# Attention scores formed a second time, transposed, in place of transposing probabilities, with eight PSUM banks dealt from a table

## The chip, the core and the metric

The program runs on one NeuronCore of a Trainium2 chip, as one launch. Its time is the device time of that core in microseconds, the median of several executions. The profile is one further execution, recorded by the hardware profiler. The engines are named as the profile does: PE is TensorE (PEld its loading of weights), DVE is VectorE, ACT is ScalarE, POOL is GpSimd, and SP is SyncE, which issues most DMAs.

## What is computed

The reference is one decoder layer on 8 sequences (batches) of 112 tokens of width 256, all in float32: a self attention with one head, a cross attention with 16 heads of width 16 on 375 context rows, a second self attention with 16 heads, a dense feed-forward, and last a mixture of eight experts in which every token takes one.

```python
x = _layernorm(x + _L0_attn_ref(x, ...))
# inside _L0_xattn_ref
ca = _mha(input_tensor, ctx_tensor, ctx_attn_mask, cq_w, cq_b, ck_w, ck_b, cv_w, cv_b)
x = _self_output(ca, input_tensor, co_w, co_b, co_g, co_be)
sa = _mha(x, x, None, sq_w, sq_b, sk_w, sk_b, sv_w, sv_b)
x = _self_output(sa, x, so_w, so_b, so_g, so_be)
inter = jax.nn.gelu(x @ fi_w + fi_b, approximate=False)
x = _self_output(inter, x, fo_w, fo_b, fo_g, fo_be)
# inside _mha, 16 heads of width 16
scores = jnp.einsum('bqhd,bkhd->bhqk', q, k) / np.sqrt(D // H).astype(np.float32)
scores = scores + mask
probs = jax.nn.softmax(scores, axis=-1)
out = jnp.einsum('bhqk,bkhd->bqhd', probs, v)
# inside _L0_ffn_ref
expert = jnp.argmax(scores, axis=1)
out = alpha * y + (1.0 - alpha) * feats
```

## The kernel before

Every engine walks the same list of steps, `STEPS`, that a string of words, `ORDER`, spells out: a word is a stage, and the n-th time it stands there it is that stage's n-th piece. An engine does its own part of each step, in that order, and waits on semaphores for the others. So the string alone sets in what order each engine meets the work. The first attention's stages begin with a (aqk, as, at, av, ay, ab, ax), the cross attention's with c, the second self attention's with s, the feed-forward's are f1 and f2, and zf, zx, sc, rk, al route the tokens to experts and scatter them by DMA. "first" are the first-layer products of experts 0 and 1 that are already done inside the list; the remaining experts follow as a plain loop.

The 16 heads of a batch are worked in four groups of four (`HG`), so cross and self attention have 32 groups each; self attention runs 8 groups behind (`LAG`). A head has only 16 of the 128 rows; the four heads of a group lie on four strips of 32 rows, and each strip also holds 16 rows of another head, which are zero in the query (`qzC`, `qzS`). A group passes through these steps:

- qk (L695 cross, L701 self): eight products, four on the row strips at a time, into the four score banks.
- cm (L1064): for each head one pass of DVE adds the mask, negates, copies to SBUF and keeps the maximum; sm (L1070): one maximum for the four self heads.
- ACT takes the exponential of each head with its own maximum as bias and sums the row (L1311, L1322).
- ct and st (L711): PE transposes the probabilities, 12 blocks of 112x125 and 4 of 112x112 a group, into one of two bank_pt; ACT copies them out (L1331).
- cn, sn (L995) and pr (L718): the sums' reciprocals are spread by POOL, transposed by PE, and copied by ACT.
- pv (L733): for two groups (a half batch of cross and one of self), products of values and transposed probabilities, on four column strips; DVE multiplies by the reciprocals (L989).

The projections between them are ck and cv (keys and values of the context), cq, sqk, sv, and cy, sy with their norms. DVE takes ck (L1046), cq and sqk (L957), av (L971), ax (L1030), cx and sx (L1040) out of PSUM. PSUM has four score banks, two bank_pt and two bank_out; the last two kinds go round in turn:

```python
def out_slot(n):
    if n >= RO:
        pe.wait_ge(out_free, n - RO + 1)
    return out_bank[n % RO]
```

The mask is loaded by SP as rows for all 112 partitions; SP's next mask waits until the masked scores of the batch before are done.

## Time and profile before

| what | value |
|---|---|
| median of 3 executions | 390.45 us (389.74 to 390.95) |
| the profiled execution, from its first to its last instruction | 392.0 us |
| PE busy | 378.6 us, 97% |
| DVE busy | 255.9 us, 65% |
| ACT busy | 245.1 us, 63% |
| POOL busy | 128.2 us, 33% |
| DMA moved | 48.89 MB, 125 GB/s on average |

The profiled execution stands 1.55 us above the median. The profile's busy time is the union of an engine's instructions; a matmul's length in it holds the way through the array too, so that neighbours overlap, and what one costs in a row is read from the distance between starts. A float32 product is recorded as two matmuls, a transpose as one.

### The profile page before, as it was taken

Reading aid. Unit: us, or ns where it says so; the run is one execution under the profiler, and the core shown is the slowest. Engines: PE = TensorE matmul, PEld = TensorE weight load, DVE = VectorE, ACT = ScalarE, POOL = GpSimd, SP = SyncE. Lnnn points to the kernel's source line nnn. Section 1 sums busy time; section 2 is a strip of 40 time slices with the busy share of each in tenths; the row PEclk is TensorE's granted clock in tenths of the full one; section 3 lists DMA queues with packets and bytes.
Section 4 is the critical chain, followed back from the end, with each engine's and each line's share of the span. In section 5 each row is a group of like instructions: output and inputs, shape, how many; then the busy total and the mean of one; then the engine's idle time right before and its main releaser. Section 6 shows DMA issues by size and latency. Waiting matters only on the chain.

```text
span 392.0 us, 10254 instructions
## 1 busy us (share of the span) xinstructions
PE 378.6 (97%) x3630; PEld 321.0 (82%) x3630; DVE 255.9 (65%) x883; ACT 245.1 (63%) x821; POOL 128.2 (33%) x257
## 2 busy tenths in 40 slices
PE   8999999999999999999999999999999999989992
PEld 8876887888878888888888888878889998979671
DVE  5468787788767778688687944555868765224431
ACT  1107767998887988998989899599422252222230
POOL 5231315115024032133130404314646456622331
PEclk9999999999999999999999999999999999989997
DMA  7981170200403112052000003783000459999100
GB/s 214 305 268 41 26 215 35 85 2 1 125 1 85 43 41 79 18 215 95 14 2 3 13 3 129 316 321 133 16 25 29 150 173 391 424 424 421 63 14 32
DMA packets 14278, 48.89 MB, mean 125 GB/s; under 512 B 2048, under 2 KB 8672, under 8 KB 12304
## 3 DMA queue, kind: packets, MB, share of 16 engines
q1 hardware_dynamic: 12256, 35.58, 26.9%
q0 software_dynamic: 1824, 12.35, 7.7%
q8 instruction: 31, 0.51, 0.5%
q10 hardware_dynamic: 144, 0.26, 0.2%
q14 instruction: 23, 0.19, 0.2%
HBM read 41.44 MB, written 4.91 MB: 118 GB/s over the span
## 4 chain that ended last, share of the span: by engine, by line
PE 85%; ACT 6%; DMA 5%; DVE 2%; issue 1%; POOL 1%; POOLq 0%; DVEq 0%; ACTq 0%
PE bank_pt L711 14%; PE bank_out L546 12%; PE bank_scores L695 7%; PE bank_out L733 6%; PE bank_out L571 6%; PE bank_out L532 6%; PE bank_out L539 5%; PE bank_out L757 5%; PE bank_scores L560 5%; DMA arena<-x_slots 5%; PE bank_pt L747 4%; PE bank_out L600 3%; ACT arena L1322 2%; PE bank_scores L701 2%; ACT L1322 1%
## 5 line engine op out<-in xcount | busy, mean ns | idle before, releaser
L1311 ACT ACTIVATE arena<-arena,negmaxc 112x375 f32<-112x375 f32 x128 | 77.1, 607 | 19.4 <-DVE negmaxc L1064 19.0
L1064 DVE CUSTOM_DVE_ANT_0 arena<-bank_scores,arena 112x375 f32<-112x375 f32 x128 | 65.6, 541 | 17.2 <-PE bank_scores L701 12.1
L1331 ACT ACTIVATE arena<-bank_pt 125x448 f32<-125x448 f32 (+1 forms) x128 | 65.3, 543 | 15.3 <-PE bank_pt L711 11.2
L711 PE MATMUL bank_pt<-ident,arena 112*125 112x112 f32 (+1 forms) x512 | 70.0, 271 | 0.0
L711 PEld LDWEIGHTS bank_pt<-ident,arena 112*125 112x125 f32 (+1 forms) x512 | 62.8, 175 | 7.1 <-issue 0.9
L546 PE MATMUL bank_out<-arena 128*112 128x256 f32 (+1 forms) x224 | 57.8, 383 | 0.0
L1322 ACT ACTIVATE arena<-bank_scores,negmaxs 112x112 f32<-112x112 f32 x128 | 43.7, 358 | 1.1 <-DVE negmaxs L1070 0.3
L1377 ACT ACTIVATE arena<-bank_scores,consts 128x128 f32<-128x128 f32 x64 | 18.2, 369 | 40.1 <-PE bank_scores L560 40.1
L546 PEld LDWEIGHTS bank_out<-arena 128*112 128x112 f32 (+1 forms) x224 | 37.0, 181 | 7.2 <-issue 1.8
L1432 POOL TENSOR_TENSOR vareps<-meanvar,scal 112x1 f32<-112x1 f32 (+1 forms) x47 | 9.4, 200 | 99.8 <-DVE meanvar L935 91.8
L560 PE MATMUL bank_scores<-arena 128*128 128x128 f32 x256 | 30.4, 276 | 0.9 <-issue 0.9
L560 PEld LDWEIGHTS bank_scores<-arena 128*128 128x128 f32 x256 | 29.6, 192 | 1.7 <-issue 1.5
L571 PE MATMUL bank_out<-arena 128*128 128x256 f32 x128 | 30.5, 395 | 0.0
L695 PE MATMUL bank_scores<-arena 32*112 32x375 f32 x256 | 28.8, 518 | 0.3
L1435 POOL TENSOR_TENSOR rstd<-vareps,scal 112x1 f32<-112x1 f32 (+1 forms) x47 | 26.6, 566 | 3.7
L571 PEld LDWEIGHTS bank_out<-arena 128*128 128x128 f32 x128 | 25.0, 199 | 3.4
L733 PE MATMUL bank_out<-arena 125*32 125x112 f32 (+1 forms) x1024 | 27.4, 260 | 0.0
L747 PE MATMUL bank_pt<-arena 128*128 128x256 f32 (+1 forms) x128 | 26.7, 357 | 0.0
L1322 ACT ACTIVATION_READ_ACCUMULATOR arena<-bank_scores,negmaxs 112x1 f32 x128 | 26.7, 208 | 0.0
L757 PE MATMUL bank_out<-arena 128*128 128x256 f32 x112 | 25.6, 382 | 0.4 <-ACT arena L1355 0.4
L733 PEld LDWEIGHTS bank_out<-arena 125*32 125x32 f32 (+1 forms) x1024 | 24.1, 109 | 2.1 <-issue 0.7
L1311 ACT ACTIVATION_READ_ACCUMULATOR arena<-arena,negmaxc 112x1 f32 x128 | 25.1, 196 | 0.0
(193 smaller groups left out, 660.2 us busy)
## 6 DMA issues: line engine op xcount, KB each, us to landing
arena<-moe SPq DMA_DIRECT2D x8, 2048.0 KB, 11.4
arena<-ctxT SPq DMA_DIRECT2D x8, 375.0 KB, 3.7
arena<-mask SPq DMA_DIRECT2D x8, 164.1 KB, 3.4
x_slots<-arena SPq DMA_DIRECT2D x8, 130.0 KB, 2.4
arena<-x_slots SPq DMA_DIRECT2D x8, 130.0 KB, 5.7
arena<-weights SPq DMA_DIRECT2D x2, 512.0 KB, 6.9
arena<-rows SPq DMA_DIRECT2D x1, 1024.0 KB, 13.6
arena<-weights SPq DMA_DIRECT2D x1, 1024.0 KB, 6.2
```

What stands on the lines that cost most here:

```text
L546: last = mm(dst[0:rows, 0:D], src[:, k], w[:, k], start=k == 0, stop=k == C - 1)
L560: last = mm(bank[2 * (t % 2) + f // 4][:, f % 4 * 128:(f % 4 + 1) * 128], w1[:, c, f * 128:(f + 1) * 128], xsT[:, t % 2, c], start=c == 0, ...
L571: last = mm(bank[6 + t % 2][:, 0:D], hidT[:, t % 2, f], w2[:, f], start=f == 0, stop=f == FC - 1)
L695: last = mm(score_bank[j][0:S, 0:KX], qzC[at, u % 2, m, p], keysT[at, u % 2, m], start=True, stop=True)
L711: last = nc.tensor.transpose(dst[0:kp, j * S:(j + 1) * S], probs[0:S, (n % 2) * HG + j, c * kp:(c + 1) * kp], ident[0:S, 0:S])
L733: last = mm(dst[32 * j:32 * j + 32, at:at + S], v[:, c, cols:cols + 32], probsT[0:kp, (2 * h + p) % RT, c, j * S:(j + 1) * S], start=p == ...
L747: last = mm(dst[:, at * n:(at + 1) * n], fi_sb[:, k, f * 128:(f + 1) * 128], x3T[:, k, blocks[0] * BLOCK:blocks[0] * BLOCK + n], start=k = ...
L757: last = mm(dst[:, 0:D], hiddenT[:, f, at], fo_sb[:, f], start=f == 0, stop=f == FC - 1)
L1064: v.tensor_tensor_reduce(out=probsC[0:S, i % (2 * HG)], in0=score_bank[j][0:S, 0:KX], in1=masks[0:S, u % 2], scale=-1.0, scalar=3.0e38, op ...
L1311: a.activation(probsC[0:S, i % (2 * HG)], probsC[0:S, i % (2 * HG)], ACT.Exp, bias=negmax["c"][0:S, u, at:at + 1], scale=-1.0, accum_out=s ...
L1322: a.activation(probsS[0:S, (i % 2) * HG + j], score_bank[j][0:S, SELF_AT:SELF_AT + S], ACT.Exp, bias=negmax["s"][0:S, u, at:at + 1], accum ...
L1331: a.activation(probsT[0:kp, n % RT, c], pt_bank[PT[stage, i] % RP][0:kp, 0:HG * S], ACT.Copy).then_inc(pt_free, 1)
```

## The change

- The probabilities are not transposed any more. qk still forms the scores with a query per row, but only their maxima are taken from it: cm is now two passes of DVE per visit (one per pair of banks), each with one maximum for cross (2x375 elements) and one for self (2x112), negated. sh transposes the maxima of two groups on PE (32 transposes in all, as pr had), and DVE adds them into rows of the queries `qz` that were zero; the keys hold a one in that row, and in another row the mask. tk then forms the scores again with keys and query changed over: 12 cross and 4 self products a group, a key per row, already less their maximum and masked. ex takes one exponential per pair of banks, straight into `probsT`. The values hold columns of ones, so that pv gives the sums too; there is no sum by ACT, and cn, sn, pr, ct and st are gone.
- pv's result is split by head rows with two multiply-adds, a shuffle, a reciprocal and a product on DVE and one copy on ACT.
- ck, av, ax, cx and sx are taken out by ACT instead of DVE; ck writes the keys twice (one copy per parity of the heads), and ACT's queue issues two DMAs per batch that write the mask into the keys' rows. PE waits for these before a batch's first qk.
- All eight banks are one pool. `deal_banks` walks the list of steps once and gives each step the bank (a visit of qk or tk: two pairs) that was free the longest; PE waits for the reader of the work that held it.
- `ORDER` is new. Among other things f1 begins after 26 qk visits where it began after 34, four of the 16 "first" stand ahead of the last sc, and 19 tk stand directly beside a qk.
- At the start DVE clears its maxima and a strip of seven banks, and PE's first product waits for that.

```diff
-    "aqk*2 as aqk at aw as av*2 as at ay ck*2 ab cv as ax at av cq aqk cm*2 qk cm at cm ck as ay qk cm*2 av cv ab ct cm ct cm cv ax ct "
+    "aqk*2 as aw av at as av ay aqk ck at ab ax as ck cq at cv av as ay cv qk cm ay cm ck aqk qk ab cm av cm ax qk cm*2 cq ck sh as qk cm at "
...
+BY_ACT = ("as", "at", "av", "ax", "ck", "cx", "sx", "zx", "f1")
...
+def deal_banks():
...
+        for k in range(OUT_STAGES.get(stage[0], 0)):
+            n = OUT[stage] + k
+            b = min(range(BANKS) if tile_after is None else LAST_BANKS, key=age)
+            slot_bank[n], slot_after[n] = b, reader[b]
+            free_at[b], reader[b] = at[stage], ("slot", n)
+        if stage in VISIT:
+            assert tile_after is None
+            halves = min((max(age(y), age(y + 1)), max(age(x), age(x + 1)), x, y) for x in range(BANKS - 1) for y in range(BANKS - 1)
+                         if abs(x - y) > 1 and max(age(x), age(x + 1)) <= max(age(y), age(y + 1)))[2:]
...
+            pe.wait_ge(score_cleared, 1)
...
-                            last = mm(score_bank[j][0:S, 0:KX], qzC[at, u % 2, m, p], keysT[at, u % 2, m], start=True, stop=True)
+                            last = mm(strips[j][0:S, 0:KX], qz[at, 0, u % 2, m, p], keysT[at, u % 2, m, p], start=True, stop=True)
...
-                    for j in range(HG):
-                        last = nc.tensor.transpose(dst[0:kp, j * S:(j + 1) * S],
-                                                   probs[0:S, (n % 2) * HG + j, c * kp:(c + 1) * kp], ident[0:S, 0:S])
...
+                elif stage == "sh":
+                    pe.wait_ge(negmax_ready, MAXED["cm", 4 * i + 3] + 1)
+                    dst = out_slot(slot)
+                    for kind, h in halves(i):
+                        last = nc.tensor.transpose(dst[:, kind * S:(kind + 1) * S], negmax[0:S, i % 2, kind], ident[0:S, 0:S])
+                    last.then_inc(out_full, 1)
+                elif stage == "tk":
+                    pe.wait_ge(*out_read("sh", i // 2))
+                    strips = score_strips(VISIT[stage, i])
+                    if i < GROUPS:
+                        u, g, m, p = group(i)
+                        for c in range(KC):
+                            for j in range(HG):
+                                at = slice(32 * j, 32 * j + 32)
+                                last = mm(strips[j][0:KP, c * S:(c + 1) * S], keysT[at, u % 2, m, p, c * KP:(c + 1) * KP], qz[at, 0, u % 2, m, p],
+                                          start=True, stop=True)
+                    if i >= LAG:
+                        u, g, m, p = group(i - LAG)
+                        for j in range(HG):
+                            at = slice(32 * j, 32 * j + 32)
+                            last = mm(strips[j][0:S, EXP_AT:EXP_AT + S], KTs[at, u % 2, m, p], qz[at, 1, u % 2, m, p], start=True, stop=True)
+                    last.then_inc(score_full, 1)
...
+            v.memset(negmax.rearrange("p r k n -> p (r k n)"), 0.0).then_inc(setup_dve, 1)
+            v.memset(banks[96:128, 0:BANKS - 1, EXP_AT:EXP_AT + S], 0.0).then_inc(score_cleared, 1)
...
+                elif stage == "sh":
...
+                    for p in range(2):
+                        to = qz[:, ks, i // C % 2, i % C, p]
+                        last = v.scalar_tensor_tensor(to, src[:, ks], hmask[:, 1 - p:2 - p], to, ALU.mult, ALU.add)
...
+                    link(v.scalar_tensor_tensor(row_sums[:, ks], src[:, ks, 1], hmask[:, 0:1], lower_heads[:, i % 2, ks, 0], ALU.mult, ALU.add))
+                    v.scalar_tensor_tensor(head_rows[:, ks], src[:, ks, 0], hmask[:, 0:1], lower_heads[:, i % 2, ks, 1], ALU.mult, ALU.add)\
+                        .then_inc(dve_read, 1)
+                    linked()
+                    link(v.stream_shuffle(head_sums[:, ks], row_sums[:, ks], SWAPPED))
+                    linked()
+                    link(v.reciprocal(head_sums[:, ks], head_sums[:, ks]))
...
+                    v.tensor_tensor(OT[:, ks, i % C], head_rows[:, ks], head_sums[:, ks], ALU.mult).then_inc(heads_ready, 1)
...
-                    v.tensor_tensor_reduce(out=probsC[0:S, i % (2 * HG)], in0=score_bank[j][0:S, 0:KX], in1=masks[0:S, u % 2],
+                    for kind in kinds_of(n):
+                        read = slice(0, KX) if kind == 0 else slice(SELF_AT, SELF_AT + S)
+                        last = v.tensor_reduce(negmax[0:S, n // 2 % 2, kind, at:at + 2 * HD + 1:2 * HD],
+                                               half_scores(visit, half)[0:S, :, read], AX.X, ALU.max, negate=True)
...
+                    a.activation(probsT[0:used, lo:hi, n % RT, 2 * half:2 * half + 2],
+                                 half_scores(visit, half)[0:used, :, lo * S:hi * S].rearrange("p j (b s) -> p b j s", s=S),
+                                 ACT.Exp).then_inc(probs_ready, 1)
```

How this moves the instructions is seen on two engines. First PE in the middle of the attention, where a term of the prediction removes one row and adds another; before (L711 are ct and st, L695 and L701 qk, L733 pv, L718 pr, the others projections):

```order
L711 MATMUL bank_pt<-ident,arena 125x112 x4
L711 MATMUL bank_pt<-ident,arena 112x112 x4
L695 MATMUL bank_scores<-arena 112x375 x4
L701 MATMUL bank_scores<-arena 112x112 x4
L733 MATMUL bank_out<-arena 32x112 x64
L695 MATMUL bank_scores<-arena 112x375 x4
L701 MATMUL bank_scores<-arena 112x112 x4
L711 MATMUL bank_pt<-ident,arena 125x112 x4
L718 MATMUL bank_pt<-ident,recipsc 128x112
L718 MATMUL bank_pt<-ident,recipss 128x112
```

Now, at a like place (L771 and L777 are tk, L749 and L755 qk, L791 pv, L761 sh):

```order
L749 MATMUL banks<-arena 112x375 x4
L755 MATMUL banks<-arena 112x112 x4
L771 MATMUL banks<-arena 125x112 x12
L777 MATMUL banks<-arena 112x112 x4
L749 MATMUL banks<-arena 112x375 x4
L755 MATMUL banks<-arena 112x112 x4
L791 MATMUL banks<-arena 32x112 x64
L749 MATMUL banks<-arena 112x375 x4
L755 MATMUL banks<-arena 112x112 x4
L694 MATMUL banks<-ident,arena 112x112
L598 MATMUL banks<-arena 125x256 x2
L761 MATMUL banks<-ident,arena 128x112 x2
```

The transposes that stood in blocks of four between the projections are gone; a visit of 16 tk products stands between two visits of qk, with nothing between them.

Then DVE in the same part, which PE waits for at sh and at its banks; before (L1064 cm with its read-out, L1070 sm, L989 two pv, L995 reciprocals):

```order
L1064 ISA arena,negmaxc<-bank_scores,arena 112x375
L1064 ISA negmaxc 112x1
L1070 TENSOR_REDUCE negmaxs<-bank_scores 112x4
L1064 ISA arena,negmaxc<-bank_scores,arena 112x375
L1064 ISA negmaxc 112x1
L989 TENSOR_TENSOR arena<-bank_out,arena 128x112 x4
L995 RECIPROCAL sumss<-sumss 112x8
```

Now (L1124 are the maxima, two for each half of a visit, L1056 sh, L1028 and L1033 sqk, L1064 to L1075 pv):

```order
L1056 SCALAR_TENSOR_TENSOR arena<-banks,hmask,arena 128x2x112 x2
L974 TENSOR_TENSOR arena<-banks,arena 125x8x2x16
L1106 TENSOR_SCALAR arena<-arena,meanvar,rstd 112x256
L1028 SCALAR_TENSOR_TENSOR arena<-banks,consts,qmask 128x224 x2
L1033 SCALAR_TENSOR_TENSOR arena<-banks,hmask,k_bias 128x2x112 x2
L1124 TENSOR_REDUCE arena<-banks 112x2 x4
L1064 SCALAR_TENSOR_TENSOR arena<-banks,hmask,arena 128x224
L1065 SCALAR_TENSOR_TENSOR arena<-banks,hmask,arena 128x224
L1068 STREAM_SHUFFLE arena<-arena 128x224
L1070 RECIPROCAL arena<-arena 128x224
L1075 TENSOR_TENSOR arena<-arena 128x2x112
```

In place of one masked copy per head DVE has one maximum per pair of heads and kind, and the one or two products of a pv have become a chain of five passes.

## Rows read from the trace of the kernel before

**Rows 1.** The page's busy times and costliest groups: line, operation, shapes, busy us, mean ns.

```profile
PE 378.6 (97%) x3630; PEld 321.0 (82%) x3630; DVE 255.9 (65%) x883; ACT 245.1 (63%) x821; POOL 128.2 (33%) x257
...
L711 PE MATMUL bank_pt<-ident,arena 112*125 112x112 f32 (+1 forms) x512 | 70.0, 271 | 0.0
```

**Rows 2.** Busy time by stage: stretch, its length, each engine's busy us, granted clock, DMA.

```profile
30.00:230.00 200.00, 199.73 (x2335) 166.62 (x2334) 154.53 (x532) 171.82 (x595) 51.46 (x107) 1.00 0.18 56
...
350.00:360.00 10.00, 10.00 (x57) 8.96 (x56) 4.28 (x14) 2.29 (x8) 4.50 (x7) 0.83 1.01 422
```

**Rows 3.** The chain of waits, its shares of the span by line.

```profile
by line: PE bank_pt L711 14.3%; PE bank_out L546 12.0%; PE bank_scores L695 6.9%; PE bank_out L733 6.1%; PE bank_out L571 5.7%; PE bank_out L532 5.5%; PE bank_out L539 5.2%; PE bank_out L757 5.0%; PE bank_scores L560 4.7%; DMA arena<-x_slot
```

**Rows 4.** The chain of waits in order of time, near the end: start us, us, what.

```profile
315.04 5.36 PE bank_scores L560 x48
...
330.10 18.01 DMA arena<-x_slots
```

**Rows 5.** Time line of PE near the end: start, us, what, idle time before.

```profile
348.60 0.44 PE L580 MATMUL bank_pt<-ident,arena 128*128 128x128 f32 x2 [1.91 <-DVE arena L1198]
```

**Rows 6.** Time line of PE from 171 to 176 us.

```profile
171.94 0.37 PE L701 MATMUL bank_scores<-arena 32*112 32x112 f32 x8
172.25 1.03 PE L711 MATMUL bank_pt<-ident,arena 112*112 112x112 f32 x8
...
174.59 1.02 PE L711 MATMUL bank_pt<-ident,arena 112*125 112x112 f32 x8
175.45 0.81 PE L546 MATMUL bank_out<-arena 128*112 128x256 f32 x3
```

**Rows 7.** Time line of PE at two pv in a row.

```profile
104.36 3.28 PE L733 MATMUL bank_out<-arena 125*32 125x112 f32 x128
107.69 0.90 PE L695 MATMUL bank_scores<-arena 32*112 32x375 f32 x8
```

**Rows 8.** Busy time by stage of one line: L711 on PE and PEld, then L1064 on DVE.

```profile
30.00:230.00 200.00, 63.88 (x468) 58.04 (x469) 1.00 0.18 56
...
sum 392.00, DVE 66.18; mean DVE 16.55
```

**Rows 9.** DVE's groups with shapes kept apart: busy us, mean ns.

```profile
L1070 DVE TENSOR_REDUCE negmaxs<-bank_scores 112x4 f32<-112x448 f32 x32 | 19.6, 614 | 3.8 <-PE bank_scores L701 3.7
...
L957 DVE SCALAR_TENSOR_TENSOR arena<-bank_out,consts,qmask 128x224 f32<-128x224 f32 x32 | 12.8, 442 | 2.1 <-PE bank_out L532 1.1 <-PE bank_scores L701 0.8
...
L1040 DVE TENSOR_SCALAR arena<-bank_out,consts 128x112 f32<-128x112 f32 x32 | 11.0, 385 | 2.9 <-PE bank_out L552 2.8 <-issue 0.2
...
L1046 DVE TENSOR_SCALAR arena<-bank_out,consts 128x375 f32<-128x375 f32 x16 | 9.7, 603 | 2.1 <-PE bank_out L539 1.9
...
L989 DVE TENSOR_TENSOR arena<-bank_out,arena 128x112 f32<-128x112 f32 x32 | 7.5, 269 | 13.5 <-issue 7.8 <-PE bank_out L733 5.1 <-ACT arena L1342 0.4
```

**Rows 10.** Single lines: count, ns at least, median and at most, first and last start.

```profile
L981 DVE TENSOR_REDUCE negmaxa<-bank_pt x8: 265/274/275, 9.2 to 92.3; 112x1 f32<-112x112 f32 x8
...
L995 DVE RECIPROCAL sumsc<-sumsc x16: 152/193/203, 41.8 to 228.1; 112x8 f32<-112x8 f32 x16
...
L1002 DVE RECIPROCAL recipsa<-sumsa x8: 153/158/165, 19.3 to 145.0; 112x1 f32<-112x1 f32 x8
...
L695 PEld LDWEIGHTS bank_scores<-arena x256: 167/170/172, 28.3 to 220.7; 32*112 32x112 f32 x128
```

**Rows 11.** DMA issues on the page: count, KB each, us to landing.

```profile
arena<-mask SPq DMA_DIRECT2D x8, 164.1 KB, 3.4
```

**Rows 12.** Time line of the start.

```profile
2.08 3.02 DVE L893 TENSOR_SCALAR qmask<-qmask 128x2 f32<-128x2 f32 x1
...
3.15 0.43 SPq L422 DMA_DIRECT2D arena<-weights  x1
...
4.40 2.84 PE L600 MATMUL bank_out<-arena 128*128 128x112 f32 x18
```

**Rows 13.** Time line of PE's loads of weights.

```profile
171.22 0.29 PEld L695 LDWEIGHTS bank_scores<-arena 32*112 32x112 f32 x8 [0.34 <-issue]
```

More of the change, by code:

```diff
@@ L39 @@
 NR = 6
[L40 removed]
+BANKS = 8
 EPS = 1e-5
@@ L107 @@
 SETUP = 18
+SETUP_DVE = 14
+SWAPPED = [(n + HD) % (2 * HD) for n in range(2 * HD)]
 EARLY_PIECES = FIRST_PIECE[1 + next(q for q, blocks in enumerate(FEED) if BLOCKS - LATE - 1 in blocks)]
@@ new lines @@
+OUT_STAGES["as"], OUT_STAGES["at"] = 1, 1
+OUT, N_OUT = number(OUT_STAGES)
+BY_ACT = ("as", "at", "av", "ax", "ck", "cx", "sx", "zx", "f1")
+SLOTS = [(n + k, stage[0] in BY_ACT) for stage, n in OUT.items() for k in range(OUT_STAGES[stage[0]])]
+ACT_READS = {n: i for i, n in enumerate(n for n, by_act in SLOTS if by_act)}
+DVE_READS = {n: i for i, n in enumerate(n for n, by_act in SLOTS if not by_act)}
+VISIT, _ = number({"qk": 1, "tk": 1})
+VISITED = list(VISIT)
+MAXED, _ = number({"cm": 1})
+EXPED, N_EXPED = number({"ex": 1})
@@ new lines, with age @@
+LAST_BANKS = (4, 6, 7)
+TILE_STAGES = ("wm", "ei", "first", "tot")
+def deal_banks():
+    at = {stage: n for n, stage in enumerate(STEPS)}
+    free_at, reader = [-1] * BANKS, [None] * BANKS
+    slot_bank, slot_after, visit_banks, visit_after, tile_after = {}, {}, [], [], None
+    def age(b):
+        return free_at[b]
+    for stage in STEPS:
+        if stage[0] in TILE_STAGES and tile_after is None:
+            tile_after = [reader[b] for b in range(BANKS) if b not in LAST_BANKS and reader[b] is not None]
+        for k in range(OUT_STAGES.get(stage[0], 0)):
[7 more added lines that the diff above has]
+                         if abs(x - y) > 1 and max(age(x), age(x + 1)) <= max(age(y), age(y + 1)))[2:]
+            visit_banks.append(halves)
+            visit_after.append([reader[b + k] for b in halves for k in range(2)])
+            for half, b in enumerate(halves):
+                read_by = ("cm" if stage[0] == "qk" else "ex", 2 * stage[1] + half)
+                for k in range(2):
+                    free_at[b + k], reader[b + k] = at[read_by], ("visit", VISIT[stage], half)
+    return slot_bank, slot_after, visit_banks, visit_after, tile_after
@@ L299, in decoder_layer @@
         tile_token = sb("tile_token", [128, TILES], U32)
[L301 to L305 removed]
+        psum = ctx.enter_context(nc.psum_tensor("banks", [128, BANKS * 512], F32))
+        banks = psum[:, :].rearrange("p (b s) -> p b s", b=BANKS)
+        bank = [psum[:, b * 512:(b + 1) * 512] for b in range(BANKS)]
         total_of = bank[5][:, 384:384 + E]
@@ L585, in _ @@
             for n in range(WARM_FIRST):
-                mm(bank[0][:, 0:128], ident[:, :], ident[:, :], start=True, stop=True)
+                mm(bank[7][:, EXP_AT:EXP_AT + 128], ident[:, :], ident[:, :], start=True, stop=True)
+            pe.wait_ge(score_cleared, 1)
+            tiles_begun = False
             for stage, i in STEPS:
                 kind, slot = stage[0], OUT.get((stage, i))
+                if stage in TILE_STAGES and not tiles_begun:
+                    tile_banks()
+                    tiles_begun = True
                 if stage == "aqk":
@@ L728, in _ @@
                         for p in range(2):
-                            for c in range(kc):
+                            at = (2 * kind + p) * S
+                            for c, b in enumerate(blocks):
                                 for j in range(HG):
@@ L1349, in _ @@
                         act.wait_ge(out_full, OUT["f2", blocks[-1] - KEPT_BLOCKS] + 1)
-                    act.wait_ge(pt_full, PT[stage, i] + 1)
+                    src = full(slot)
                     runs = [(0, n)] if first_block + len(blocks) <= KEPT_BLOCKS else [(0, BLOCK), (BLOCK, n)]
```

505 lines of the change are left out of this document (241 added, 264 removed), and 25 rows, old and new, of the table ORDER.

## The prediction

> **What bounds the kernel now.** I read the page's busy shares first, then busy time by stage, then the chain of waits, then the time lines of TensorE (PE) and VectorE (DVE). PE is busy 378.6 of 392.0 us, DVE 255.9, ScalarE (ACT) 245.1 [rows 1]. By stage it is clearer: from 30 to 230 us, where nearly all score visits lie, PE is busy 199.73 of 200 us and DVE 154.53, that is 77% [rows 2]. The chain of waits says the same: its largest item is the transposes of probabilities, L711, with 14.3% of the span [rows 3]. So a microsecond taken from PE before 312 us is worth about one, as long as no other engine becomes the bound; DVE is the one that could. After 312 us PE runs the experts, beside a long transfer that ends a wait of PE (18.01 us on the chain, PE idle 1.91 us) [rows 4, 5].
>
> **The change, part by part.** Everything is counted against the profiled 392.0 us. The median of the runs shown is 390.45, so the profile lies 1.55 above it; I take that off at the end.
>
> 1. *Transposes go.* 384 cross and 128 self transposes of L711. Eight of 125 columns take 0.86 us from their start (174.59) to that of the next group (175.45), 0.108 each [rows 6]; over all of them the chain gives 14.3% of 392.0, 56 us [rows 3]. Term: -56. The 32 transposes of the reciprocals (pr) are replaced by 32 of the maxima (sh) in the same shape: 0.
>
> 2. *Transposed products come.* A tk visit does 12 cross and 4 self products, each with 32 rows against 112 columns, four at a time on the four row strips. The nearest row has the same form: L701, 8 records (four products, two records each), from 171.94 to the next group at 172.25, 0.31 us for two rounds of four, with the change back to full-height work in it [rows 6]. L733, four at a time on column strips, takes 3.33 us for 128 records (104.36 to 107.69), 0.104 a round [rows 7]. So a round is about 0.1, and 0.1 of L701's 0.31 is the change of mode. With 125 columns of weights I take 0.108, the transposes' pitch. 32 cross visits of 6 rounds: 20.7; 32 self parts of 2 rounds at 0.1: 6.4. Changes of mode: 80 for 40 visits, but in the new order 19 tk stand directly beside a qk, which saves two each: 42 x 0.1 = 4. Term: +31. Bounds: 1024 records at L733's 0.026 give 27, all at L701's 0.31 per eight give 40. PE net -25, between -29 and -16.
>
> 3. *DVE is loaded anew.* Out go, by busy time: the masked copies L1064 (66.2 with their read-outs, the stage sum of that line) [rows 8], L1070 19.6, L1046 9.7, L1040 11.0, L989 7.5, half of L957 6.4, 24 smaller copies (av, ax, self keys) at L1040's 0.385, 9 [rows 9], and the 32 reciprocals of L995 at 0.19, 6 [rows 10]: 136 us. In come 128 maxima, 64 over 2x375 and 64 over 2x112 elements. L1070 takes 614 ns for 448 elements; the slope from L981 (274 ns for 112) is 1.02 ns an element [rows 9, 10], so 0.92 and 0.39, less some 0.04 where they follow each other: 79 us. The cross queries: 32 at L1040's 0.34, 11; the self keys: 16 at L957's 0.40, 6; sh: 40 at 0.34 to 0.40, 15. The heads' chain at pv (two multiply-adds, a shuffle, a reciprocal, a product, each waiting for the one before): 12 of 2.1 and 8 of 1.7, 39. Sum 150, net +14. What I can't price is the reciprocal over 224 elements and the shuffle. Eight columns take 152 to 203 ns (L995), one takes 153 to 165 (L1002) [rows 10]. The medians' slope, 5 ns an element, would make each 224-wide one 1.3 us, +15 in all; the shortest of both are equal, so I take it like any other 224-element pass, 0.4.
> In the dense stretch that is what matters: 91% of L711 lies in 30 to 230 us (63.88 of 70.0) [rows 1, 8]. With that share, PE falls from 200 to 177 there and DVE rises from 154.5 to 167: 94% where it was 77%. PE will have to wait now and then, at sh (which needs four maxima passes, 4.6 us of DVE) and for its banks. A qk beside a tk needs all eight banks, so PE waits there for whatever was written last to be read, at most about 0.6 us (a read of 0.4 and PE's tail of 0.2): 19 places, up to 11 us. I take half of that, 6, and 3 for bursts of DVE work: +9, between 0 and +18.
>
> 4. *ACT gets lighter.* Its exponentials and copies per head (384 passes) become 80 exponentials of up to 896 elements; though the keys and the copies of av, ax, cx and sx move over from DVE, it writes fewer elements in fewer passes (350 instructions in the new program, 558 in the old). It was not the bound at 245.1 us [rows 1] and is less so: 0. Its loads of function tables go from 11 to 9 by the order. The 16 mask writes now sit on its queue and PE waits for them before a batch's first qk; between that and the batch's last ck the order has at least 4 us of PE work, so a landing of 3.4 us [rows 11] is covered (uncovered it would cost 1 or 2 us a batch). SP loses its wait for the masked scores, nothing is late on it.
>
> 5. *Start.* PE's first product now waits until DVE has cleared a strip of every bank. DVE's small L893 took 3.02 us there while POOL filled memory, so this clearing may end near 6 us, not before PE's first product at 4.40 [rows 12]: up to 1.6 us late. It is hidden by the wait for W3 and W4, issued only at 3.15 [rows 12]: 0, at most +1.6.
>
> 6. *Tail.* In the new order four of the 16 first-layer steps stand ahead of the last sc; before, none did. They are 0.45 us each (48 records in 5.36) [rows 4]. The tail's transfers hang on the scatter that follows this sc, so PE reaches them earlier and waits longer: +2 (0 to +4).
>
> Sum: 392.0 - 56 + 31 + 9 + 2 = 378.0, less 1.55: **376.5 us**.
>
> **A rule that speaks against it.** The rows show two rounds on the same four strips inside 0.31 us, and eight loads of weights 32x112 in 0.29 us, though one takes 0.17 (L695) [rows 6, 10, 13]: loads run side by side and beside products. The Trainium skill, "TensorE: Matmul & The Clock Gate", Part 3, says that a load overlaps with running products only when its row group differs. By that rule each second round here would wait for a load of its own; by the page's figure of columns / 1.2 ns, 104 ns, 256 rounds would come to some 52 us instead of 27, an estimate by which the whole gain is gone. The trace disagrees: 0.31 us would have been over 0.4.
>
> **The rivals.**
> *Nothing waits.* DVE at 94% still fits; 199.73 of 200 us speak for an order that keeps PE fed [rows 2]. 392.0 - 25 + 2 = 369, so 367.5.
> *DVE becomes the bound.* If the reciprocals cost their slope (+15) and the chains leave DVE idle for 5% between links, the dense stretch takes (167 + 0.91 x 15) x 1.05 = 190 us in place of PE's 177, +13; with the banks' 6 that is 392.0 - 25 + 2 + 19 = 388, so 386.5. For it: five chained links per pv; against it: DVE's prices before already hold its waits. The Trainium skill, "TensorEngine Tiling", PSUM Bottleneck, warns of just this: tiling speeds up TensorE but not the reading of PSUM. No row here shows it yet.
> *The clock falls (slower).* After PE idled 1.91 us at 348.6, the stretch from 350 to 360 us shows a granted clock of 0.83, where it is 1.00 otherwise: part of it at the lower of the two levels, 1.7 us lost [rows 2]. If PE waits some 2 us at the sh of each pair of visits, each costs 3.6 us. The gain is gone from seven such places on (25 - 2 over 3.6); at eight of the 20 it is 392.0 - 25 + 2 + 8 x 3.6 = 398, so 396. Against it: the order puts at least 2 us of PE work between most sh and what they wait for.
> *The new products don't overlap (slower).* Each round of four then pays its load, 0.17 (the length of L695's) [rows 10], beside 0.1: 256 rounds, 69 us instead of 27: 392.0 - 56 + 73 + 9 + 2 = 420, so 418.5. Against it stands L701 itself [rows 6].
>
> **How the numbers follow.** About 0.3%, 1.2 us, is what a measurement of this kernel can tell from no change. Forecast 0.55; nothing waits 0.17; DVE the bound 0.16; the clock 0.08; no overlap 0.04. Faster: the first two, and 0.11 of the third: 0.83. Same: the rest of the third, 0.05. Slower: the last two, 0.12. The forecast's own bounds are 364 (PE -29, few waits) to 388 (PE -16, waits +12). The range reaches from 364, which takes in the case without waits, to 390, which takes in DVE as the bound; the two slower cases are left out.
>
> **What would show it.** Right: 8 tk records on the time line in about 0.2 us, the visit with cross and self about 1.0; PE busy over 95% in the stretch of the visits, DVE 90% or more; waits of PE for maxima and exponentials of some 10 us in all; the exponentials of 896 elements under 1 us. Wrong: a tk visit over 1.5 us, a 224-wide reciprocal over 1 us, a granted clock under 1 between 30 and 300 us, or PE idle by more than 20 us there.

## The result, and the profile after

The changed kernel takes 423.6 us (median of 4 runs, 422.26 to 426.72), the kernel before 390.38 us beside it (389.74 to 390.95): 1.087 times as long, 95% interval 1.082 to 1.091. It is slower by 8.7%; the forecast was 376.5 us, 3.6% faster, and even its two slower cases, 396 and 418.5, lie below. Ratios and medians, here and in the experiments, leave out a run that lies over 1.5% above the fastest of its kernel. The profiled execution has a span of 422.0 us, 30.0 more than the 392.0 before.

The page of the changed kernel: span; busy time, share and instructions of each engine; PE's busy tenths and its granted clock in 40 slices; the chain of waits by engine and by line.

```profile
span 422.0 us, 10665 instructions
...
PE 373.7 (89%) x4142; PEld 302.4 (72%) x4142; DVE 287.2 (68%) x791; ACT 160.1 (38%) x339; POOL 119.3 (28%) x225
...
PE   8989979999998798987988997988999899759992
...
PEclk9999999999999999999899999899999699998998
...
PE 62%; DVE 17%; DMA 7%; issue 6%; ACT 3%; POOL 3%; ACTq 1%; DVEq 0%; POOLq 0%
PE banks L598 9%; PE banks L771 6%; DMA arena<-x_slots 6%; PE banks L584 5%; PE banks L749 5%; DVE arena L1070 5%; PE banks L612 4%; PE banks L791 4%; PE banks L804 4%; PE banks L623 4%; DVE arena L1124 4%; PE banks L814 3%; PE banks L657 3%; PE banks L591 3%; PE banks L777 2%
```

PE is busy 373.7 us, only 4.9 less than before, and not busy for 48.3 us (422.0 - 373.7), where it was 13.4 (392.0 - 378.6) [rows 1]. Its row of tenths is no longer a row of nines. Up to the last score of the experts' choice (337.1 us, 310.0 before) PE is idle for 31.9 us, 3.0 before; behind it for 16.4, 10.4 before. Added up over the view of waits, DVE ends 18.1 of the 31.9 us and ACT 7.3; two lines of that view (who waits for whom: us in total, times, longest):

```profile
PE banks L632 <- DVE arena L1253: 8.1, 2, 5.1
PE banks L598 <- DVE arena L1075: 4.0, 4, 2.1
```

The first stands behind the last score, in the experts' part; the second is the output projection that waits for the heads. The chain of waits ran through PE for 85% of the span before, with the transposes as its largest item [rows 3]; now VectorE (DVE) has 17% of it, 72 us, and the reciprocal, L1070, is its costliest line there with 5%. ScalarE (ACT) fell from 245.1 to 160.1 us, as said; DVE rose from 255.9 to 287.2.

Busy time by stage, columns as in [rows 2]: stretch, its length, busy us of PE, its loads, DVE, ACT, POOL, granted clock, DMA.

```profile
30.00:230.00 200.00, 182.09 (x2601) 139.06 (x2600) 162.32 (x370) 89.37 (x148) 40.44 (x72) 0.99 0.16 51
100.00:200.00 100.00, 88.87 (x1366) 68.00 (x1358) 84.66 (x188) 46.34 (x75) 20.41 (x36) 1.00 0.16 51
230.00:312.00 82.00, 73.10 (x749) 60.24 (x748) 60.65 (x192) 37.66 (x82) 22.65 (x48) 0.98 0.30 113
312.00:342.00 30.00, 28.12 (x190) 26.27 (x191) 17.25 (x81) 8.46 (x30) 14.15 (x31) 0.89 0.18 62
```

From 30 to 230 us PE is busy 182.1 of 200 (199.73 before [rows 2]) and DVE 162.3. Neither is full. And in that time less is done: the last value product starts at 300.1 us (278.6 before).

What the new work costs, on PE's time line (start, us, line) and in DVE's groups with shapes kept apart (busy us, mean ns, idle time before):

```profile
120.97 0.92 PE L771 MATMUL banks<-arena 32*125 32x112 f32 x24
121.71 0.38 PE L777 MATMUL banks<-arena 32*112 32x112 f32 x8
122.02 1.12 PE L598 MATMUL banks<-arena 128*112 128x256 f32 x4
```

```profile
L1124 DVE TENSOR_REDUCE arena<-banks 112x2 f32<-112x750 f32 x64 | 59.3, 933 | 18.5 <-PE banks L755 13.3 <-PE banks L749 5.2
L1124 DVE TENSOR_REDUCE arena<-banks 112x2 f32<-112x224 f32 x64 | 23.9, 383 | 3.0 <-PE banks L755 3.0
L1070 DVE RECIPROCAL arena<-arena 128x224 f32<-128x224 f32 x12 | 18.6, 1553 | 0.4
...
L1070 DVE RECIPROCAL arena<-arena 128x112 f32<-128x112 f32 x8 | 6.8, 853 | 0.3
```

The tk records start at 120.97, the self ones at 121.71, the next stage at 122.02: 0.74 and 0.31 us, 1.05 for a whole visit. The products overlap as forecast. The maxima take 933 and 383 ns, near their forecasts of 0.92 and 0.39 us. But the reciprocal takes 1553 ns for 224 elements, four times the 0.4 us that I took, and 853 for 112: 25.5 us in all (18.6 + 6.8, rounded).

And one piece of the chain of waits in order of time (start, us, what); the reciprocal, L1070, stands on the chain ten times between 100 and 260 us:

```profile
104.74 1.45 PE banks L791 x53
106.19 1.44 DVE arena L1124 x3
107.63 0.36 DVE arena L1064
...
108.70 1.56 DVE arena L1070
...
110.34 0.40 DVE arena L1075
...
110.79 0.13 PE banks L598
110.92 1.15 DVE arena L1124 x2
```

The value products end at 106.19. DVE, which takes its instructions in order, has three maxima passes to do first; then come the multiply-adds, the shuffle, the reciprocal and the product of the heads, 3.1 us, and only then (110.79) can the output projection L598 start. PE did other work meanwhile, until it had none: it was idle for 0.39 us before L598. Then two more maxima passes must come before the next visit. Here two in-order queues wait for each other.

The longest wait of PE up to the last score stands behind the same chain (time lines of DVE, PE and its loads: start, us, what, idle time before):

```profile
259.16 1.55 DVE L1070 RECIPROCAL arena<-arena 128x224 f32<-128x224 f32 x1
260.91 0.39 DVE L1075 TENSOR_TENSOR arena<-arena 128x224 f32<-128x224 f32 x1 [0.20 <-DVE arena L1070]
261.22 0.57 DVE L1056 SCALAR_TENSOR_TENSOR arena<-banks,hmask,arena 128x112 f32<-128x112 f32 x2
...
262.32 0.40 PEld L777 LDWEIGHTS banks<-arena 32*112 32x112 f32 x8 [3.19 <-DVE arena L1056]
262.35 0.64 PE L777 MATMUL banks<-arena 32*112 32x112 f32 x8 [2.81 <-DVE arena L1124]
```

The products of tk, L777, wait for the maxima that L1056 (sh) adds into the queries; PE's idle time of 2.81 us is put down to the pass behind it, though the load of weights before it waited for L1056. The maxima have nothing to do with the heads, but in DVE's queue they stand behind two heads' chains, each with a reciprocal of 1.55 us (255.71 and 259.16). So a dear pass delays also what doesn't use its result.

The clock, in stretches of 4 us with the columns as above:

```profile
196.00:200.00 4.00, 1.89 (x10) 1.28 (x8) 3.76 (x8) 2.85 (x5) 0.00 (x0) 1.00 0.00 0
200.00:204.00 4.00, 3.71 (x22) 2.59 (x21) 3.93 (x11) 0.00 (x0) 0.74 (x2) 0.63 0.00 0
228.00:232.00 4.00, 2.44 (x13) 1.90 (x11) 3.76 (x9) 1.51 (x4) 1.46 (x2) 1.00 0.07 18
232.00:236.00 4.00, 3.06 (x26) 2.39 (x26) 3.50 (x8) 0.84 (x2) 0.00 (x0) 1.00 0.04 11
258.00:262.00 4.00, 1.53 (x8) 1.00 (x6) 3.76 (x9) 0.00 (x0) 0.00 (x0) 1.00 0.00 0
262.00:266.00 4.00, 3.65 (x16) 2.73 (x17) 2.30 (x7) 0.60 (x2) 0.80 (x2) 0.57 0.00 0
328.00:332.00 4.00, 2.18 (x14) 1.92 (x15) 2.12 (x7) 0.81 (x2) 0.00 (x0) 0.85 0.77 256
332.00:336.00 4.00, 4.00 (x22) 4.00 (x21) 3.13 (x14) 1.20 (x4) 2.38 (x7) 0.50 0.12 49
```

In three places PE was busy for only about half of a stretch (1.89, 1.53, 2.18 of 4 us; one wait each, of 2.11, 2.81 and 1.88 us), and the next stretch shows a granted clock of 0.63, 0.57 or 0.50: in part or wholly the lower of the two levels, 1.2 instead of 2.4 GHz. Not every such wait is followed by this: from 228 to 232 us PE was busy for 2.44, with a wait of 2.51 us that ended at 232.94, and the clock stayed at 1.00. Over the span the mean is 0.977, so by an estimate 9.7 us are lost (422.0 x 0.023), 3.9 before (392.0 x 0.010).

### The profile page after: what moved, and what is told of

Read it like the earlier page. It is cut to its first block, busy times and chain, and to the rows that moved or that the text cites. A ratio compares the mean times of both kernels' runs of the same rounds, so it can differ in the third digit from the quotient of the medians.

```text
span 422.0 us, 10665 instructions
## 1 busy us (share of the span) xinstructions
PE 373.7 (89%) x4142; PEld 302.4 (72%) x4142; DVE 287.2 (68%) x791; ACT 160.1 (38%) x339; POOL 119.3 (28%) x225
## 4 chain that ended last, share of the span: by engine, by line
PE 62%; DVE 17%; DMA 7%; issue 6%; ACT 3%; POOL 3%; ACTq 1%; DVEq 0%; POOLq 0%
PE banks L598 9%; PE banks L771 6%; DMA arena<-x_slots 6%; PE banks L584 5%; PE banks L749 5%; DVE arena L1070 5%; PE banks L612 4%; PE banks L791 4%; PE banks L804 4%; PE banks L623 4%; DVE arena L1124 4%; PE banks L814 3%; PE banks L657 3%; PE banks L591 3%; PE banks L777 2%
## 5 line engine op out<-in xcount | busy, mean ns | idle before, releaser
L1124 DVE TENSOR_REDUCE arena<-banks 112x2 f32<-112x750 f32 (+1 forms) x128 | 77.7, 658 | 21.5 <-PE banks L755 16.3
L1408 ACT ACTIVATE arena<-banks 125x896 f32<-125x896 f32 (+2 forms) x80 | 57.5, 766 | 44.9 <-PE banks L777 35.9
L598 PE MATMUL banks<-arena 128*112 128x256 f32 (+1 forms) x224 | 60.0, 397 | 4.8 <-DVE arena L1075 4.0
L598 PEld LDWEIGHTS banks<-arena 128*112 128x112 f32 (+1 forms) x224 | 38.0, 186 | 15.2 <-DVE arena L1075 6.0
L771 PEld LDWEIGHTS banks<-arena 32*125 32x125 f32 x768 | 24.3, 183 | 14.9 <-issue 7.0
L749 PE MATMUL banks<-arena 32*112 32x375 f32 x256 | 29.1, 520 | 6.1 <-DMA arena<-mask 1.6
L771 PE MATMUL banks<-arena 32*125 32x112 f32 x768 | 29.5, 282 | 5.5 <-ACT arena L1408 1.5
L612 PE MATMUL banks<-arena 128*128 128x128 f32 x256 | 32.8, 287 | 0.9 <-issue 0.9
L612 PEld LDWEIGHTS banks<-arena 128*128 128x128 f32 x256 | 31.6, 201 | 1.7 <-issue 1.5
L804 PE MATMUL banks<-arena 128*128 128x256 f32 (+1 forms) x128 | 28.0, 368 | 2.5 <-DVE arena L1124 2.5
L623 PE MATMUL banks<-arena 128*128 128x256 f32 x128 | 30.1, 392 | 0.0
L791 PE MATMUL banks<-arena 125*32 125x112 f32 (+1 forms) x1024 | 28.0, 260 | 2.2 <-issue 1.9
L791 PEld LDWEIGHTS banks<-arena 125*32 125x32 f32 (+1 forms) x1024 | 24.5, 110 | 4.9 <-issue 2.9
L623 PEld LDWEIGHTS banks<-arena 128*128 128x128 f32 x128 | 24.9, 199 | 3.3
L804 PEld LDWEIGHTS banks<-arena 128*128 128x128 f32 x128 | 22.2, 197 | 5.6 <-DVE arena L1124 2.7
L1070 DVE RECIPROCAL arena<-arena 128x224 f32<-128x224 f32 (+1 forms) x20 | 25.5, 1273 | 0.7
L584 PEld LDWEIGHTS banks<-arena 128*128 128x128 f32 x192 | 22.9, 191 | 3.9 <-issue 2.3
```

The source lines that it names most:

```text
L584: last = mm(dst[:, m * S:(m + 1) * S], w[:, k, m * 128:(m + 1) * 128], src[:, k], start=k == 0, stop=k == C - 1)
L598: last = mm(dst[0:rows, 0:D], src[:, k], w[:, k], start=k == 0, stop=k == C - 1)
L612: last = mm(bank[2 * (t % 2) + f // 4][:, f % 4 * 128:(f % 4 + 1) * 128], w1[:, c, f * 128:(f + 1) * 128], xsT[:, t % 2, c], start=c == 0, ...
L623: last = mm(bank[6 + t % 2][:, 0:D], hidT[:, t % 2, f], w2[:, f], start=f == 0, stop=f == FC - 1)
L749: last = mm(strips[j][0:S, 0:KX], qz[at, 0, u % 2, m, p], keysT[at, u % 2, m, p], start=True, stop=True)
L771: last = mm(strips[j][0:KP, c * S:(c + 1) * S], keysT[at, u % 2, m, p, c * KP:(c + 1) * KP], qz[at, 0, u % 2, m, p], start=True, stop=True)
```

## The experiments

Theory A: DVE has too much to do, above all the reciprocals. Theory B: what it costs is the order, in which one in-order queue is made to wait for another. As a mark that doesn't depend on what follows the routing I use the start of the last score of the experts' choice (its load of weights, in the view of single lines, last number of the first and last start): 310.0 us before, 337.1 after.

```profile
L763 PEld LDWEIGHTS bank_out<-consts,arena x28: 186/192/192, 258.6 to 310.0; 128*128 128x128 f32 x28
```

```profile
L820 PEld LDWEIGHTS banks<-consts,arena x28: 186/192/333, 271.1 to 337.1; 128*128 128x128 f32 x28
```

**e1, e2, e3: less work for DVE, in the written order.** e1:

```diff
-link(v.reciprocal(head_sums[:, ks], head_sums[:, ks]))
+link(v.tensor_scalar(head_sums[:, ks], head_sums[:, ks], 0.0, 1.0 / 64, ALU.mult, ALU.add))
```

> The changed kernel with VectorE's 20 reciprocals replaced by a constant (a multiply-add of the same width, some 0.4 us); the heads are then not divided by their sums, so the routing after them differs, and the last value product's time is to be read beside the whole time. Theory A (VectorE's in-order queue is what TensorE waits for, and the reciprocals stand on it: 25.5 us, on the chain of waits for 19): VectorE's busy time falls by 17 us and the whole time by 12 to 20, to 404 to 412. Theory B (the waits come from the order and from banks, whatever VectorE's passes cost): under 5 us, 419 to 424. If the reciprocal were all that went wrong (my forecast was 376.5): 385 or less.

Without the reciprocals the last score starts at 320.0 us (column "first and last start"):

```profile
L820 PEld LDWEIGHTS banks<-consts,arena x28: 186/192/333, 253.7 to 320.0; 128*128 128x128 f32 x28
```

17.1 us earlier: 19.7 us taken from DVE (25.5 less the constant's 5.8) were worth 17.1. As theory A has it, in size. The granted clock up to there is as without the edit (1.00 from 30 to 230 us and 0.94 after, against 0.99 and 0.95). The whole time, 439.2 to 452.3 us, says nothing: the undivided heads change the routing, and the experts' part then takes 126 us instead of 85. The time up to the last score still is 10.0 us behind the kernel before.

e2, the three read-outs on ScalarE (the self keys and queries likewise):

```diff
-last = v.tensor_scalar(qz[:, 0, i % 2, m, p], src[:, m * S:(m + 1) * S], qmask[:, p:p + 1], q_bias[:, m, p:p + 1],
-                       ALU.mult, ALU.add)
+last = a.activation(qz[:, 0, i % 2, m, p], src[:, m * S:(m + 1) * S], ACT.Identity, bias=q_bias[:, m, p:p + 1], scale=qmask[:, p:p + 1])
```

> The changed kernel with the read-outs of the cross queries, the self queries and the self keys moved from VectorE to ScalarE (64 VectorE passes, some 25 us, become 96 ScalarE passes of some 0.35 us, 33 us, on an engine that is busy 160 us). Theory A (VectorE's queue is late, and TensorE waits for it): the time falls by 10 to 25 us, to 398 to 414. Theory B (order and banks): no gain, 420 to 428, as ScalarE's exponentials only come later.

433.5 and 439.8 us in two runs, 10 to 16 slower than the changed kernel, though DVE is 20.8 us lighter. Theory A as I put it falls here. The stages of e2:

```profile
30.00:230.00 200.00, 175.28 (x2431) 134.01 (x2432) 138.74 (x302) 110.07 (x220) 39.06 (x70) 0.98 0.16 51
230.00:345.00 115.00, 104.19 (x1032) 86.82 (x1024) 73.61 (x236) 51.24 (x118) 35.65 (x73) 0.91 0.23 86
```

DVE is busy 138.7 of 200 us now, 69%, and PE falls further, to 175.3, with a granted clock of 0.98 and 0.91. ACT's queue is in order too, and the passes that moved stand in it among exponentials that wait for PE: in the view of waits PE's waits for ACT come to 19.7 us (7.3 without the edit), those for DVE to 20.3 (26.2).

e3, both edits at once:

> Both together: no reciprocals (a constant in their place, heads not divided) and the three read-outs on ScalarE. VectorE is then some 42 us lighter. Theory A: the gains add up in part, 385 to 400, and TensorE's idle time before its last value product falls from about 27 us to under 12. Theory B: 415 or more.

457.9 us, with the same change of routing as e1. The last score starts at 334.1 us, 14 later than in e1 alone. The gains of less work for DVE do not add up; what it was worth depends on where it stands.

**e4, e5: another order, nothing else.** The table was searched anew, with the durations of the changed kernel's trace for each stage, each engine taking its instructions in order. One of its lines before and after:

```diff
-    "ay cx tk ex*2 sh sqk av tk ex qk cm as ex cm cv*2 sv tk ex qk cm*2 ex pv*2 qk cm ax ck*2 cm cq sh at cy aqk tk qk ex cm cb ex as cv cm "
+    "qk cv cy tk ex sh cb ay cv ex cq pv cx av tk ex*2 sqk ex*2 cm tk ck cm qk cm ck qk cm cv pv sv cm*2 qk av sh aqk cv ex ab cy tk ax "
...
```

> The changed kernel with nothing altered but the table of the order (and the banks that are dealt out from it): stages are moved so that TensorE finds its inputs ready, with the durations of the changed kernel's trace, the dear reciprocal among them. Theory B (the products are as cheap as forecast or nearly, and what costs the time is that the written order leaves TensorE waiting for VectorE's and ScalarE's in-order queues): idle time of TensorE before the last value product falls from 27 us to under 8, the last score of the experts' choice ends at about 305 us in place of 337, and the whole time is 380 to 392. Theory A (VectorE has too much to do, above all the reciprocals): reordering can't take work from it, so 405 or more. Theory D (the granted clock falls with the new products themselves): 405 or more too, with a granted clock under 0.98.

1.009 times the kernel before, interval 1.006 to 1.012: 394.8 us (392.8 to 397.2), 29 faster than the changed kernel with the same instructions. The banks are dealt out from the table, so they change with it; this run does not separate the two. The page, and the stage from 30 to 230 us:

```profile
span 395.5 us, 10663 instructions
...
PE 368.9 (93%) x4142; PEld 296.5 (75%) x4142; DVE 286.9 (73%) x791; ACT 157.1 (40%) x337; POOL 119.5 (30%) x225
```

```profile
30.00:230.00 200.00, 190.43 (x2691) 144.82 (x2683) 172.18 (x395) 94.48 (x160) 43.57 (x79) 1.00 0.17 52
```

PE is busy 190.4 of 200 us there (182.1 in the written order) and DVE 172.2 (162.3); the reciprocals are all still there. Not busy is PE for 26.6 us instead of 48.3. Up to the last value product PE is idle for 11.7 us between its products, where it was 27.2 in the written order and under 8 was expected. Theory B holds for most of the loss, but the time is a little over its range: 315.0 for the last score, 22.1 earlier, where 305 was expected; 4.4 us more are gained behind it (80.5 us to the end, 84.9 before the edit). Theory D, that the clock falls with the new products themselves, is out: they are the same here, at a clock of 1.00 from 30 to 230 us. What is left is in part the clock. Between 264 and 276 us, columns as above:

```profile
264.00:268.00 4.00, 2.51 (x50) 1.92 (x51) 3.44 (x11) 1.66 (x5) 1.95 (x6) 0.92 0.26 57
268.00:272.00 4.00, 4.00 (x33) 2.70 (x31) 2.75 (x10) 1.44 (x4) 0.00 (x0) 0.50 0.89 336
272.00:276.00 4.00, 4.00 (x23) 2.87 (x25) 2.07 (x13) 0.00 (x0) 0.00 (x0) 0.50 1.03 436
```

PE is busy 2.51 of 4 us, with four idle pieces of 0.63, 0.18, 0.84 and 0.39 us up to 267.64, and then 8 us run at 0.50. Of this one kernel's runs the fastest, 392.8 us, had a mean granted clock of 0.991, the profiled one, 397.2 us, 0.980: 0.011 of 395 us is 4.3, and the times differ by 4.4.

> The order of the run before, and a constant in place of the reciprocals (heads not divided, so the routing differs and the experts' part is longer; read the end of the last score of the experts' choice). In the written order the reciprocals' 17 us cost 17 us up to there (337.5 against 320.3). Theory B: with the new order most of that is covered, so leaving them out gives 1 to 5 us against the run before. Theory A: again 12 to 17 us.

Last score at 308.8 us, against 315.0 in e4: 6.2, between the two expectations. In the written order the same edit was worth 17.1. The reciprocals cost more where the order left them uncovered, but they are not free in this one either. The whole time, 432.0 us, says as little as in e1. Up to the last score PE's time without work is near what the prediction allowed, so it shows what else is missing; the stretch up to there, before and in e5:

```profile
0.00:310.00 310.00, 306.98 (x3106) 259.14 (x3106) 220.86 (x754) 223.75 (x749) 95.64 (x211) 1.00 0.29 95
```

```profile
0.00:308.80 308.80, 295.66 (x3622) 234.61 (x3622) 233.49 (x670) 135.97 (x266) 86.09 (x178) 0.99 0.27 89
```

PE is idle for 13.1 us, 3.0 before: 10 more, where the sum had +9. But it is busy for only 11.3 us less, where the sum had 25.

**e6, e7: two more orders.** e6 differs from e4 in the table alone; e7 has e2's edit and a table of its own.

> The reordered kernel (e4) with its order moved once more, so that what is left of TensorE's idle time (11.7 us before the last value product in e4) comes in smaller pieces: in e4 three pieces of 0.4 to 0.8 us within 5 us stood just before the granted clock fell to 0.50. Theory D' (the clock falls after idle pieces that stand close together, and costs some 5 us of e4): the granted clock stays above 0.98 from 200 to 306 us and the time is 388 to 394. Rival (the clock falls for another reason, or nothing is left to gain in the order): 395 to 400.

1.019 times the kernel before (1.018 to 1.021), 398 us. From 200 to 306 us the granted clock is 0.98, e4 had 0.95 (e4's row, then e6's):

```profile
200.00:306.00 106.00, 102.66 (x1162) 84.35 (x1161) 84.12 (x257) 50.79 (x108) 34.01 (x72) 0.95 0.24 91
```

```profile
200.00:306.00 106.00, 102.04 (x1158) 83.37 (x1158) 85.11 (x260) 49.44 (x106) 33.87 (x69) 0.98 0.24 92
```

The clock stayed up, yet the time did not fall: it is in the rival's range. That no order has more to give, one further order does not show, nor does it show what the clock costs in e4.

> The read-outs of the cross queries, self queries and self keys moved from VectorE to ScalarE as in e2, but with an order of its own. In the written order that move made it slower, 440 in place of 423. Theory B (an in-order queue costs what the order makes it wait, not what it has to do): with its own order the same move is no longer slower than e4: 388 to 397. Rival (the passes are simply dearer on ScalarE, or ScalarE's exponentials come too late behind them in any order): 405 or more.

1.019 (1.017 to 1.022), 398 us, just over the range of theory B and well under the 405 of its rival. The move that cost 10 to 16 us in the written order costs some 3 in its own:

```profile
PE 371.1 (94%) x4142; PEld 298.4 (75%) x4142; DVE 266.9 (67%) x729; ACT 186.5 (47%) x431; POOL 118.5 (30%) x225
```

DVE has 20 us less to do than in e4 and the time is no better, so there DVE's load by itself is not the bound. ACT has 29 us more, so a gain on DVE may be spent there.

**e8, e9: the reciprocal doubled.** Outputs and routing stay as they are.

```diff
 link(v.reciprocal(head_sums[:, ks], head_sums[:, ks]))
+linked()
+link(v.reciprocal(row_sums[:, ks], head_sums[:, ks]))
```

> The changed kernel as it was, with every reciprocal followed by a second one of the same size whose result nobody reads (outputs and routing unchanged): 25 us more on VectorE, each on the chain of the heads. Theory A with the written order: the time rises by 15 to 28 us, to 438 to 452 (leaving the reciprocals out gave 17 us up to the last score). If VectorE had slack there: under 8, 424 to 431.

1.170 (1.166 to 1.173): 455.6 us, 32 more, over the upper end; DVE's busy time rose by 25.5.

```profile
span 450.3 us, 10685 instructions
...
PE 386.0 (86%) x4142; PEld 307.9 (68%) x4142; DVE 312.7 (69%) x811; ACT 160.3 (36%) x339; POOL 119.4 (27%) x225
```

More than its own length: PE's time without work grows from 48.3 to 64.3 us (450.3 - 386.0) and its busy time by 12.3, as the clock falls (0.938 over the span, 0.977 without).

> The same second reciprocal in the reordered kernel e4. Leaving the reciprocals out gave 6 us there. Theory B (the new order covers most of VectorE's work): the time rises by 5 to 15 us, less than in the written order. Rival (VectorE is the bound in any order): by 20 or more, as much as in the written one.

1.069 (1.067 to 1.071), 417.1 us, 22 above e4: less than in the written order, but over the range of theory B and at the rival's figure. Between the two profiled runs the last score moves by 18.0, from 315.0 to 333.0.

```profile
PE 372.3 (90%) x4142; PEld 298.2 (72%) x4142; DVE 310.9 (75%) x811; ACT 157.0 (38%) x337; POOL 118.8 (29%) x225
```

So e4's order hides only some of DVE's work. Taken away, 20.3 us (25.5 - 5.2) were worth 6.2; added, 24.0 (310.9 - 286.9) cost 18 to 22. I read this as an order that stands near the point from which DVE's chain decides; no run here places that point.

**e10, e11: parts of the order.** Only the heads' stages moved (seven of the pv, three of the cy and sy, by more than two places), or only the score visits.

> The changed kernel with only the value products (pv) and the output projections (cy, sy) moved a few places in the written order; all else stands as it was. It asks how much of the 27 us that the whole new order gained (e4 against the changed kernel) hangs on the places of the heads' chain. If that chain is nearly all of it: 18 to 27 us faster, 396 to 405. If it is one part among several: 4 to 12 us, 411 to 419. If it is none: 420 to 426.

1.096 (1.089 to 1.102), 429.0 us: no gain, and above all three ranges; the interval overlaps that of the changed kernel.

> The same with only the score visits moved (qk, tk, the maxima, their transposes and the exponentials), the heads' chain left where it was. If the visits' waits for maxima, exponentials and banks are nearly all: 18 to 27 us faster, 396 to 405. If one part among several: 6 to 15 us, 408 to 417. If none: 420 to 426.

1.076 (1.069 to 1.083), 419.4 us: 4 us less, between the two lower expectations, and the intervals touch. One stage of e11:

```profile
100.00:200.00 100.00, 88.79 (x1402) 68.19 (x1396) 84.12 (x188) 46.33 (x75) 20.28 (x36) 1.00 0.17 55
```

From 100 to 200 us PE stands at 88.8 us, and at 88.9 in the changed kernel (its row above). Neither of these two moves brings back more than a little of the loss; of the orders tried only those with all stages moved did. The places are not those that e4 gives to the same stages, so what share each group has is not shown.

## Why the prediction was wrong

In the terms of the sum 44.0 us are missing, from 378.0 to the profiled 422.0.

1. *Transposes go, transposed products come* (-25): nearly right. 32 times 0.74 and 32 times 0.31 are 33.6 us by the starts, against 31. Missing: 2.6. Two rounds on the same strips take 0.31 us here too, so the rule of the Trainium skill, "TensorE: Matmul & The Clock Gate", Part 3, by which each second round would wait for its load, does not hold in this trace either. The rival without overlap is dead.
2. *DVE +14*: it rose by 31.3. The rest came nearly as forecast; the 17 us more are the reciprocal, 25.5 us where some 8 stood in the sum (20 passes of 0.4). The step that failed: "so I take it like any other 224-element pass, 0.4". I had the other bound, 1.3 us, and set it aside because the shortest 8-wide reciprocal is no longer than the shortest 1-wide one [rows 10]. But the medians are 193 and 158, and 35 ns over 7 elements was the honest slope: 5 ns an element, against the 6.25 measured ((1553 - 853) / 112). The Trainium skill, "VectorE: DVE Perf Modes", "First, the fixed hardware budget", says that a reciprocal is an iterated division with a repeat count of 8. The trace agrees in kind: six times the 1.05 of a maximum ((933 - 383) / 526). That sentence spoke against my choice, and I had not used it. Two slips of the working change no term of the sum: the slope of the maxima is 1.01 by its rows ((614 - 274) / 336), not 1.02, and the reciprocals at 5 ns an element come to some +13, not +15.
3. *Waits +9*: the step that failed most. PE's time without work grew by 34.9 us, where 11 were forecast with the tail: 23.9 are missing. I compared loads, DVE at 94% of PE's time, and priced the waits from that at 9 us. But the written order doesn't let either engine be full; DVE was busy for 81% from 30 to 230 us, PE for 91%. Shown by e4: the same instructions in another order, 29 us faster; by e2: less load on DVE in the written order, 10 to 16 us slower. Step 2 works through this one: in the written order the reciprocals were worth 17.1 us (e1), the order 22.1 (e4), both together 28.3 (e5, 337.1 to 308.8), so the two overlap. Of the waits, 6 us were to be for banks. In the view of waits some 16 us up to the last score are for an instruction that only reads another stage's bank out, some 9 for DVE and 7 for ACT; this is an estimate, sorted by what each stage takes in, and a line of the view can name the wrong one of several semaphores.
4. *The clock*, a rival at 0.08: it did fall behind waits, as at the one place before [rows 2], but by 5.8 us more than before, not 28.8. The Trainium skill, "TensorE: Matmul & The Clock Gate", "A second HAM failure mode: psum-queue depth-cycling", tells of a kernel in which PE idles briefly and often between groups of products, and the clock goes up and down. The falls shown of the changed kernel are not of this kind: each stands behind one wait of 1.88 to 2.81 us. The one in e4, behind four idle pieces of 0.18 to 0.84 us, is nearer to it.
5. What then is left of the 44.0 is 11.7 us (44.0 - 2.6 - 23.9 - 5.8): PE's busy time in lines that the change doesn't touch grew. A product before an idle piece counts with its full length, where it otherwise overlaps the next. In the trace 64 of PE's records stand before an idle piece, 17 before the change; beyond the mean distance between starts of their kind they count 11.6 us, 2.9 before. That is 8.7 of the 11.7; the cause of the other 3.0 stays open. Nor is it the waits alone that keep PE busy: in e5, with idle time near the forecast, its busy time up to the last score is 11.3 us less than before. So of the net -25 for PE less than half came even there, though the new products were priced nearly right; why is shown only in part.
6. *ACT 0, start 0, tail +2*: right. ACT is not on the chain but for 3%; the first product of the kernel proper starts at 4.38 (4.40 before [rows 12]); from the last score to the end it is 84.9 us, 82.0 before, +2.9, though PE is idle there for 6.0 us more. The masks' cover was short once, by 1.6 us.

The rival "DVE becomes the bound" (0.16, 386.5 us) had the mechanism nearest to the truth, though DVE was never full, and its price for the chains, 5% of idle time, was much too small. Three of the four signs of an error that I gave came true: a 224-wide reciprocal over 1 us, a granted clock under 1 between 30 and 300 us, PE idle by more than 20 us there (26.8 from 30 to 300); a tk visit over 1.5 us did not. How much of the 29 us falls to which pair of queues, or to the banks, stays open: e10 and e11 moved one group each, and gained nothing and 4 us. Nor did any version here beat the kernel before.

## What to carry to other kernels

When work moves from the bound engine to one that is at 77%, a comparison of loads says only what is possible; between in-order queues the written order decided here (29 us), so follow each new chain (who waits for whom, and what stands ahead of it in its queue) as closely as the loads. A change of this kind needs its order searched again with measured durations, and first of all a price for each operation that the trace doesn't have at that width. Where two bounds for such a price lie three times apart, carry both into the likeliest case.

## What the runs showed of the hardware that I had not expected

- A reciprocal on VectorE costs 6.25 ns an element and some 0.15 us besides (853 ns for 112, 1553 for 224), a maximum 1.05.
- Work taken off an engine can make a kernel slower: 20.8 us less on VectorE, 10 to 16 us more time (e2), and in its own order 3 more than e4 (e7).
- The clock adds to what idle time costs: 25.5 us more on VectorE cost 32 (e8), with 16.0 us more of idle time on TensorE and the mean granted clock down from 0.977 to 0.938.
